# Decoder layer on eight cores: the second batch's keys and first query group projected as plain fp32, directly behind the first batch's

## The chip, the cores and the metric

The kernel runs on all eight cores of one Trainium2 chip. Each core takes two of the sixteen batches and every weight; nothing is exchanged between cores. The metric is the device time in microseconds of the slowest core, the median of several executions. Below, an engine is named PE (matmul), PEld (its weight loads), DVE (vector), ACT (scalar), POOL (GpSimd) or SP (the sync engine, which only issues transfers here).

## The reference, cut to what matters

The layer is a pre-norm self attention (grouped queries, 32 query heads on 8 key heads, a band mask and a sink), a cross attention to a context, and eight experts with a router. Only the beginning matters here:

```
h = layernorm(x)                      # x: 128 tokens x 256 of each batch
proj = h @ W_qkv                      # 256 x 3072: 2048 for q, 512 for k, 512 for v
q, k, v = split(proj)
q, k = rope(q), rope(k)               # half of each head's columns is turned, the other half has angle 0
attn = softmax(mask(q k^T / 8), with sink) v
x = x + attn @ W_out
... cross attention ...
... experts ...
```

`W_qkv` is cut into six chunks of 256 x 512: `k`, `q0`, `q1`, `q2`, `q3`, `v`, in this order (`PROJ`). Keys and first query group are the chunks 0 and 1.

## The kernel before, in words

Each engine runs one program written out by hand; semaphores join them, and the order of calls in each program is the order of the work. Two batches b = 0 and b = 1 go through four self attention units each (`u` = 0 to 3, unit n = 4 b + u) and then two cross attention units each (n = 8 to 11), and then the experts. The two batches overlap: while the first one's units run, the second one's projections are interleaved.

**Two ways to project** (`project`, L455). For b = 0 a chunk is used as it landed, in plain fp32: two matmuls (one for each half of the 256 inputs, `DC` = 2) of `xn_whole` with the chunk in `stage`, L471. The records show each of these fp32 matmuls twice, so a chunk is "x4". For b = 1 the chunk has been split into a high and a low part of a faster type (`big_w_hi`, `big_w_lo`), and so have the tokens (`xn_t_hi`, `xn_t_lo`): six matmuls, L429 (hi x hi), L437 (lo x hi) and L441 (hi x lo). The split of a chunk is one copy on ACT (`split` L1259, L1266; for chunks 4 and 5 on POOL, L1564) and one subtraction on DVE (`split` L950, L948).

**After a projection**: ACT copies the unturned half of the columns with the norm's scale (`take_plain`, L1292) into `roped`; DVE multiplies the other half by cosine and sine (`rotate`, L971) into `rot`; DVE or POOL adds the parts (`add_rotated`, L982 on DVE, L1546 on POOL); PE transposes the result (`turn_qk`, L422); ACT copies it to `k_t` or `q_t` (`take_qk`, L1298 and L1303). Then PE computes the scores of a unit (`scores`, L506), DVE takes masked scores and their peaks (`peaks`, L1002), ACT exponentiates (`exponentials`, L1331), DVE inverts the sums (`inverse_sums`, L1020), POOL normalises (`normalise`, L1536), PE transposes (`turn_weights`, L422), DVE or ACT copies (`take_weights`), and PE weighs the values (`weigh_values`, L550) and projects out (`project_out`, L429, L431, L441).

**Banks and buffers.** `BANKS` and `TURNS` list who uses the two PSUM banks for projections and the two for transposes, in turns; PE waits for the reader of the use before the last. `roped` has three buffers.

**Transfers.** SP issues all weights in one queue. The six chunks of `W_qkv` go to the six `stage` buffers; chunks 6 to 9 (`W_out`) and 10 to 15 (experts) follow into the same buffers, each after its former content has been split and used (`load_chunk`, L358). `wq_sb`, the weights of the cross attention's queries, lies over `big_w_lo`; its first half covers the low parts of the chunks `k` and `q0`, so SP waits with it (L400, issue at L401) until the second batch's `q0` is projected. Behind it in SP's queue stand the last chunk of `W_out`, `wo_sb` (2 MB) and the first expert chunk; then a wait for the second batch's `q2`, and the second half of `wq_sb`, the next expert chunks and `wkckv_sb`. The first half of `wq_sb` is read by `fold_inputs(0)`, the L617 matmuls, which PE runs after `weigh_values(1)`; its second half by `fold_inputs(2)`.

PE's program around the change, before: turn_norm(0), project k, project q0, turn k, project q1, turn q0, project q2 with scores(0) in the middle, turn q1, project q3, scores(1), turn_norm(1), turn q2, project v, fold_queries(0), scores(2), turn q3, **project(1, k)**, turn_weights(0), fold_queries(1), **project(1, q0)**, scores(3), weigh_values(0), turn_weights(1) with fold_keys(0) in the middle, **turn(1, k)**, turn(1, q0), project(1, q1), fold_keys(1), project_out(0), scores(4), weigh_values(1), fold_inputs(0), turn(1, q1), project(1, q2), turn_weights(2), ...

Of the kernel before, what the change touches and what calls it, by code (L numbers as in the profile page):

```python
# [21 lines left out]
F32 = mybir.dt.float32  # L22
# [29 lines left out]
ROPE_BUF = {"k": 0, "q0": 1, "q1": 2, "q2": 0, "q3": 2}  # L52
ROPE_BEFORE = {"k": 3 - NROPE, "q0": 1 - NROPE, "q1": 4 - NROPE, "q2": 0, "q3": 2}
# [12 lines left out]
TURNS = [("ln", 0), ("k", 0), ("q0", 0), ("q1", 0), ("ln", 1), ("q2", 0), ("q3", 0), ("p0", 0), ("p1", 0),  # L66
# [5 lines left out]
BANKS = [("proj", 0, s) for s in range(6)] + [  # L72
    ("proj", 1, 0), ("proj", 1, 1), ("b", 0), ("proj", 1, 2), ("b", 1),
# [5 lines left out]
def decoder_layer(nc, x, ctx, wqkv, wout, sink, wqr_t, wkr_t, wkcq_t, wq, wkckv, wo_t, router, norm_w,  # L79
                  experts, ident, mask, rope, rope_c, tri, out):  # L80
    with ExitStack() as stack:
# [50 lines left out]
        xn_whole = sb("xn_whole", [P, DC, P])  # L132
# [19 lines left out]
        roped = [sb(f"roped{i}", [P, 8, 4, 16]) for i in range(3)]  # L152
        fold_b = [over("fold_b0", [P, 512], F32, "xn", 0), over("fold_b1", [P, 512], F32, "roped1", 0)]
# [44 lines left out]

        w_hi, qkv_lo, wout_lo, expert_lo = [sem(f"w_{x}") for x in ("hi", "qkv_lo", "wout_lo", "expert_lo")]
# [47 lines left out]
        def split_hi(k):  # L247

            if k in POOL_HI:
                return w_hi_pool, POOL_HI.index(k) + 1  # L250
            return w_hi, k + 1 - sum(p < k for p in POOL_HI)

        def split_lo(k):

            if k < SPLIT_OUT:
                return qkv_lo, k + 1
# [29 lines left out]
        def wait_proj_bank(pe, *item):  # L286
# [7 lines left out]
            elif kind == "proj":  # L294
                pe.wait_ge(rot_done, NROPE * BANKS[i][1] + which + 1)
# [61 lines left out]
        def _(sp):  # L357
            def load_chunk(k, src):  # L358
                if k >= NSTAGE:

                    sp.wait_ge(*split_lo(k - NSTAGE))
                    if k - NSTAGE < NPROJ:
                        sp.wait_ge(projected, k - NSTAGE + 1)
# [36 lines left out]
            sp.wait_ge(projected, NPROJ + PROJ.index("q0") + 1)  # L400
# [5 lines left out]
            sp.wait_ge(projected, NPROJ + PROJ.index("q2") + 1)  # L406
# [13 lines left out]
        def _(pe):  # L420
# [34 lines left out]
            def project(b, what, between=nothing):  # L455
                seq = PROJ.index(what)
                wait_proj_bank(pe, "proj", b, seq)
                if b == 0:
                    pe.wait_ge(xn_t_ready, 1)
                    place, loaded = landing(seq)  # L460
# [5 lines left out]
                    for c in range(DC):  # L466
# [4 lines left out]
                        last = nc.tensor.matmul(proj_bank("proj", b, seq)[:], xn_whole[:, c, :], chunk[:, c, :],  # L471
# [3 lines left out]
                if seq == 0:  # L475
# [6 lines left out]
            def turn_qk(b, what):  # L482
                pe.wait_ge(roped_done, b * NROPE + ROPED.index(what) + 1)
# [1231 lines left out]
```

## Time and profile before

| what | us |
|---|---|
| median of three executions | 141.97 (141.45 to 142.67) |
| the profiled execution | 143.19 |
| its span on the slowest core, core 5 | 141.5 |
| spans of the eight cores | 138.2 to 141.5 |
| PE busy, core 5 | 128.6 (91% of the span) |
| DVE, ACT, POOL busy | 100.6, 95.1, 65.6 |

The span is the time from the first to the last instruction on a core; the profiled execution took 1.7 us more than its longest span. All times of rows are microseconds from the start of the span of the core named. "Busy" of PE is drawn from modelled ends of pipelined matmuls, so that neighbouring records overlap; the start of the next record tells better how long a group held PE. The text in square brackets behind a row is idle time of its engine just before it, and who ended it.

### The profile page before, as it was taken

What the parts mean: (1) busy time and instruction counts of PE and PEld (TensorE: products, weight loads), DVE (VectorE), ACT (ScalarE), POOL (GpSimd) and SP (SyncE); (2) the same over time, 40 slices, a digit from 0 to 9 for tenths busy, and PEclk for the clock granted to TensorE, in tenths of its full rate; (3) what the DMA queues carried; (4) which work ended last, traced back from release to release, by engine and by line L of the source; (5) the groups of instructions that cost most, each with busy time, mean ns of one, the idle gap of its engine ahead of it and who ended that gap; (6) DMA issues with size and microseconds to landing.
All of it is one profiled execution on the core that took longest, in us unless ns stands there. A gap on an engine that the chain in (4) does not pass through costs nothing.

```text
span 141.5 us, 2997 instructions; the slowest of 8 cores (138.2 to 141.5 us)
## 1 busy us (share of the span) xinstructions
PE 128.6 (91%) x938; PEld 93.7 (66%) x938; DVE 100.6 (71%) x429; ACT 95.1 (67%) x298; POOL 65.6 (46%) x91
## 2 busy tenths in 40 slices
PE   0279989999999979999999999999999999999992
PEld 0123355487689667786968696774979756798782
DVE  0827489999697984646699260874984979799771
ACT  4115556999979488969969699689466577325330
POOL 4002240342999954995958699922305040600000
PEclk9999999999999999999999999999999999999999
DMA  4899999990099967999100000000000000000011
GB/s 113 141 274 306 289 245 268 285 330 35 0 250 310 385 248 229 237 272 392 65 0 5 0 0 5 0 2 0 5 2 0 0 0 0 5 2 0 0 37 37
DMA packets 6351, 16.89 MB, mean 119 GB/s; under 512 B 1472, under 2 KB 3136, under 8 KB 5952
## 3 DMA queue, kind: packets, MB, share of 16 engines
q1 hardware_dynamic: 6048, 16.54, 40.1%
q10 hardware_dynamic: 288, 0.16, 0.4%
q8 instruction: 7, 0.11, 0.3%
q14 instruction: 8, 0.07, 0.1%
HBM read 16.44 MB, written 0.26 MB: 118 GB/s over the span
## 4 chain that ended last, share of the span: by engine, by line
PE 53%; DVE 22%; POOL 6%; DMA 6%; ACT 5%; issue 5%; SPq 1%; DVEq 0%; ACTq 0%; POOLq 0%
PE turn_ps L422 9%; PE score_ps L506 6%; DMA stage<-in_wqkv 6%; PE pair_ps L550 6%; DVE probs L1002 5%; PE pair_ps L429 5%; PE proj_ps L471 4%; PE pair_ps L441 4%; PE pair_ps L431 4%; PE proj_ps L654 4%; PE proj_ps L639 3%; POOL wout_lo L1557 3%; DVE big_w_lo L948 2%; ACT probs L1331 2%; PE proj_ps L617 2%
## 5 line engine op out<-in xcount | busy, mean ns | idle before, releaser
L1331 ACT ACTIVATE probs<-probs,neg_peak 128x129 f32<-128x129 f32 (+1 forms) x96 | 37.3, 395 | 0.9 <-DVE neg_peak L1002 0.9
L1536 POOL TENSOR_TENSOR probs<-probs,inv_sum 128x1024 f32<-128x1024 f32 (+2 forms) x16 | 23.0, 1445 | 25.6 <-DVE inv_sum L1020 25.6
L1331 ACT ACTIVATION_READ_ACCUMULATOR probs<-probs,neg_peak 128x1 f32 x96 | 18.5, 193 | 0.0
L1002 DVE CUSTOM_DVE_ANT_0 probs<-score_ps,mask_sb,probs 128x128 f32<-128x128 f32 x64 | 18.2, 346 | 0.0
L1557 POOL TENSOR_TENSOR big_w_lo<-stage,big_w_hi 128x256 fp32r<-128x256 f32 x24 | 16.7, 737 | 2.9 <-ACT big_w_hi L1266 2.9
L422 PE MATMUL turn_ps<-ident_sb,probs 128*128 128x128 f32 x112 | 16.6, 278 | 1.5 <-ACT q_t L1303 0.7
L471 PE MATMUL proj_ps<-stage,xn_whole 128*128 128x512 f32 x24 | 15.2, 759 | 2.5 <-DMA stage<-in_wqkv 2.5
L422 PEld LDWEIGHTS turn_ps<-ident_sb,probs 128*128 128x128 f32 x112 | 12.5, 141 | 7.1 <-issue 3.1
L506 PEld LDWEIGHTS score_ps<-k_t,q_t 64*128 64x128 f32 x192 | 11.6, 187 | 3.6 <-issue 2.0
L506 PE MATMUL score_ps<-k_t,q_t 64*128 64x128 f32 x192 | 13.9, 285 | 0.0
L1266 ACT ACTIVATE big_w_hi<-stage 128x1024 fp32r<-128x1024 f32 x10 | 10.3, 1052 | 4.1 <-DMA stage<-in_wqkv 4.1
L1557 POOL TENSOR_TENSOR wout_lo<-stage,wout_hi 128x256 fp32r<-128x256 f32 x16 | 12.2, 796 | 1.7 <-ACT wout_hi L1266 1.7
L948 DVE TENSOR_TENSOR head_out_lo<-pair_ps,head_out_hi 128x512 fp32r<-128x512 f32 x12 | 8.2, 685 | 6.5 <-ACT head_out_hi L1356 6.5
L948 DVE TENSOR_TENSOR big_w_lo<-stage,big_w_hi 128x1024 fp32r<-128x1024 f32 x6 | 8.3, 1389 | 3.2 <-ACT big_w_hi L1266 3.2
L1356 ACT ACTIVATE head_out_hi<-pair_ps 128x512 fp32r<-128x512 f32 x12 | 7.1, 594 | 5.0 <-PE pair_ps L550 5.0
L471 PEld LDWEIGHTS proj_ps<-stage,xn_whole 128*128 128x128 f32 x24 | 4.9, 233 | 8.1 <-issue 3.5
L971 DVE SCALAR_TENSOR_TENSOR rot<-proj_ps,ln_also,rope_sb 128x256 f32<-128x256 f32 x16 | 7.0, 477 | 4.0 <-ACT roped L1292 4.0
L1350 ACT ACTIVATE probs_t<-turn_ps 128x512 f32<-128x512 f32 x11 | 6.6, 596 | 3.7 <-PE turn_ps L422 3.7
L429 PE MATMUL pair_ps<-wout_hi,head_out_hi 128*128 128x256 f32 x32 | 8.6, 302 | 0.0
L550 PE MATMUL pair_ps<-probs_t,v_n 128*64 128x512 f32 x32 | 8.6, 614 | 0.0
L1546 POOL TENSOR_TENSOR roped<-rot 128x128 f32<-128x128 f32 x12 | 5.3, 458 | 6.6 <-DVE rot L971 6.6
L422 PEld LDWEIGHTS turn_ps<-ident_sb,roped 128*128 128x128 f32 x40 | 4.5, 143 | 5.4 <-DVE roped L982 2.6
(154 smaller groups left out, 300.7 us busy)
## 6 DMA issues: line engine op xcount, KB each, us to landing
stage<-in_experts SPq DMA_DIRECT2D x6, 512.0 KB, 12.6
stage<-in_wqkv SPq DMA_DIRECT2D x5, 512.0 KB, 11.6
stage<-in_wout SPq DMA_DIRECT2D x4, 512.0 KB, 10.2
wq_sb<-in_wq SPq DMA_DIRECT2D x2, 1024.0 KB, 7.7
wo_sb<-in_wo_t SPq DMA_DIRECT2D x1, 2048.0 KB, 13.6
wkcq_sb<-in_wkcq_t SPq DMA_DIRECT2D x2, 384.0 KB, 10.9
wkcq_sb<-in_wkcq_t SPq DMA_DIRECT2D x6, 128.0 KB, 11.0
stage<-in_wqkv SPq DMA_DIRECT2D x2, 256.0 KB, 7.0
```

The source lines that it names most:

```text
L422: return nc.tensor.transpose(dst, src, ident_sb[:])
L429: nc.tensor.matmul(ps, left[0], right[0], start=start and i == 0, stop=False)
L471: last = nc.tensor.matmul(proj_bank("proj", b, seq)[:], xn_whole[:, c, :], chunk[:, c, :], start=c == 0, stop=c == DC - 1)
L506: last = nc.tensor.matmul(score_ps[j][:, m * P:(m + 1) * P], queries_of(n)[rows_j, m, :], k_t[b][rows_j, u, :], start=True, stop=True)
L550: last = nc.tensor.matmul(pv_ps[j * HD:(j + 1) * HD, :], values, probs_t[j][:], start=True, stop=True)
L948: return nc.vector.tensor_tensor(dst, whole, hi.bitcast(F32), ALU.subtract)
L1002: last = nc.vector.tensor_tensor_reduce(out=rows[buf][:, h, 1:P + 1], in0=score_ps[half][:, i * P:(i + 1) * P], in1=(mask_sb if masked els ...
L1266: nc.scalar.activation(split_place(k)[0], place, ACT.Copy).then_inc(w_hi, 1)
L1331: last = nc.scalar.activation(rows[buf][:, h, 0:count], rows[buf][:, h, 1:1 + count], ACT.Exp, bias=neg_peak[:, buf, h:h + 1], scale=-1.0, ...
L1356: nc.scalar.activation(flat(head_out[n % 2][0]), pv_ps, ACT.Copy).then_inc(o_hi, 1)
L1536: last = nc.gpsimd.tensor_tensor(probs[n % 4][:, part, :], probs[n % 4][:, part, :], inv_sum[:, n % 4, part][:, :, None].to_broadcast([P, ...
L1557: last = nc.gpsimd.tensor_tensor(lo[:, cols], landing(k)[0][:, cols], hi[:, cols].bitcast(F32), ALU.subtract)
```

## The change

The second batch's `k` and `q0` take the plain way of the first batch: two fp32 matmuls on the chunk as it landed. PE transposes the second batch's tokens inside the first projection, and projects (0, k), (1, k), (0, q0), (1, q0) in this order. Chunks 0 and 1 are not split any more, on ACT or on DVE; the remaining four are. The tokens of the second batch get one more copy on ACT (`xn_whole[1]`), their split parts are made early as well, and the additions behind the rotations of (1, k) and (1, q0) go from POOL to DVE. There is a fourth `roped` buffer, which lies over `big_w_lo`, and `xn_whole[1]` lies over `big_w_hi`. For that reason the first half of `wq_sb` waits for the transposition of (1, q0), where it waited for its projection. Stage buffers 0 and 1 are free once the second batch's projection is done, without a wait for a split. The diff at its core:

```diff
+PROJ_ORDER = [(b, what) for what in PROJ[:2] for b in range(2)] + [(b, what) for b in range(2) for what in PROJ[2:]]
+ROPE_ORDER = [item for item in PROJ_ORDER if item[1] != "v"]
+QK_ORDER = [(0, "k"), (0, "q0"), (1, "k"), (0, "q1"), (0, "q2"), (0, "q3"), (1, "q0"), (1, "q1"), (1, "q2"), (1, "q3")]
+ROPE_BUF = dict(zip(ROPE_ORDER, [0, 1, 2, 3, 0, 1, 2, 0, 2, 0]))
...
-BANKS = [("proj", 0, s) for s in range(6)] + [
-    ("proj", 1, 0), ("proj", 1, 1), ("b", 0), ("proj", 1, 2), ("b", 1),
+BANKS = [("proj", b, s) for s in range(2) for b in range(2)] + [("proj", 0, s) for s in range(2, 6)] + [
+    ("b", 0), ("proj", 1, 2), ("b", 1),
...
-        xn_whole = sb("xn_whole", [P, DC, P])
+        xn_whole = [sb("xn_whole", [P, DC, P]), over("xn_second", [P, DC, P], F32, "big_w_hi", 0)]
...
+        roped.append(over("roped3", [P, 8, 4, 16], F32, "big_w_lo", 0))
...
         @block.sync: load_chunk
-                    sp.wait_ge(*split_lo(k - NSTAGE))
+                    if k > NSTAGE + 1:
+                        sp.wait_ge(*split_lo(k - NSTAGE))
                     if k - NSTAGE < NPROJ:
-                        sp.wait_ge(projected, k - NSTAGE + 1)
+                        sp.wait_ge(projected, projected_at(0 if k > NSTAGE + 1 else 1, PROJ[k - NSTAGE]))
...
-            sp.wait_ge(projected, NPROJ + PROJ.index("q0") + 1)
+            sp.wait_ge(qk_turned, turned_at(1, "q0"))
             sp.dma_start(wq_sb[:, 0:8], wq[:, 0:8]).then_inc(ld_wq[0], 16)
...
         @block.tensor
-            project(0, "k")
+            project(0, "k", lambda: turn_norm(1))
+            project(1, "k")
             project(0, "q0")
             turn_qk(0, "k")
+            project(1, "q0")
             project(0, "q1")
             turn_qk(0, "q0")
+            turn_qk(1, "k")
             project(0, "q2", lambda: scores(0))
             turn_qk(0, "q1")
             project(0, "q3")
             scores(1)
-            turn_norm(1)
...
-            project(1, "k")
             turn_weights(0)
             fold_queries(1)
-            project(1, "q0")
             scores(3)
             weigh_values(0)
             turn_weights(1, [("b", 0)])
-            turn_qk(1, "k")
             turn_qk(1, "q0")
...
         @block.vector
-            split(0)
+            take_tokens(1)
             rotate(0, "k")
             add_rotated(0, "k")
+            rotate(1, "k")
+            add_rotated(1, "k")
             rotate(0, "q0")
             add_rotated(0, "q0")
-            split(1)
+            rotate(1, "q0")
+            add_rotated(1, "q0")
             rotate(0, "q1")
...
-            take_tokens(1)
             split(3)
             split(4)
             peaks(2)
             inverse_sums(1)
-            rotate(1, "k")
             take_weights(0, both=True)
-            rotate(1, "q0")
...
         @block.scalar
             take_tokens(0)
-            split(0)
+            take_tokens(1)
             take_plain(0, "k")
-            split(1)
+            take_plain(1, "k")
             take_plain(0, "q0")
+            take_plain(1, "q0")
             take_qk(0, "k")
             split(2)
             take_plain(0, "q1")
             take_qk(0, "q0")
+            take_qk(1, "k")
             split(3)
...
         @block.gpsimd
             normalise(1)
-            add_rotated(1, "k")
             split(SPLIT_OUT)
-            add_rotated(1, "q0")
             split(SPLIT_OUT + 1)
```

## Rows read from the trace of the kernel before

**Rows 1.** The longest core: span and granted TensorE clock.

```profile
core 5: 141.5 us, clock 1.000
```

**Rows 2.** Windows: length, then each engine's busy time (x instructions), PEclk, DMA share, GB/s.

```profile
10.06:15.43 5.37, 5.37 (x8) 2.23 (x9) 2.63 (x5) 2.48 (x3) 0.83 (x4) 1.00 1.02 311
20.93:34.35 13.42, 13.11 (x114) 8.80 (x116) 13.22 (x66) 11.80 (x46) 2.77 (x4) 1.00 0.85 247
52.00:54.00 2.00, 1.76 (x15) 1.76 (x16) 1.19 (x3) 1.55 (x6) 1.79 (x3) 1.00 0.29 78
...
52.24:109.26 57.02, 57.02 (x464) 44.02 (x464) 36.44 (x174) 46.16 (x151) 37.52 (x49) 1.00 0.25 76
```

**Rows 3.** Chain that ended last, in order of time: start, length, what.

```profile
34.16 0.12 DVE inv_sum L1020
34.35 1.90 POOL probs L1536
```

**Rows 4.** PE's timeline from the first weights to the first scores.

```profile
10.06 5.33 PE L471 MATMUL proj_ps<-stage,xn_whole 128*128 128x512 f32 x6 [1.04 <-DMA stage<-in_wqkv]
15.67 1.88 PE L471 MATMUL proj_ps<-stage,xn_whole 128*128 128x512 f32 x4
18.24 0.66 PE L422 MATMUL turn_ps<-ident_sb,roped 128*128 128x128 f32 x4 [0.69 <-DVE roped L982]
19.69 1.16 PE L506 MATMUL score_ps<-k_t,q_t 64*128 64x128 f32 x16
```

**Rows 5.** The page's groups: splits; busy us, mean ns of one, idle before.

```profile
L1266 ACT ACTIVATE big_w_hi<-stage 128x1024 fp32r<-128x1024 f32 x10 | 10.3, 1052 | 4.1 <-DMA stage<-in_wqkv 4.1
L948 DVE TENSOR_TENSOR big_w_lo<-stage,big_w_hi 128x1024 fp32r<-128x1024 f32 x6 | 8.3, 1389 | 3.2 <-ACT big_w_hi L1266 3.2
```

**Rows 6.** PE's timeline from the second batch's keys to the second unit's weights.

```profile
31.26 0.72 PE L429 MATMUL proj_ps<-big_w_hi,xn_t_hi 128*128 128x512 f32 x2
32.75 1.03 PE L422 MATMUL turn_ps<-ident_sb,probs 128*128 128x128 f32 x8
38.03 1.08 PE L550 MATMUL pair_ps<-probs_t,v_n 128*64 128x512 f32 x4
40.86 0.60 PE L422 MATMUL turn_ps<-ident_sb,roped 128*128 128x128 f32 x4
41.80 0.63 PE L422 MATMUL turn_ps<-ident_sb,roped 128*128 128x128 f32 x4 [0.34 <-POOL roped L1546]
```

**Rows 7.** DVE's timeline: the tokens' low part, and the first unit's weights.

```profile
28.78 0.42 DVE L948 TENSOR_TENSOR xn_t_lo<-turn_ps,xn_t_hi 128x256 fp32r<-128x256 f32 x1
35.33 1.28 DVE L1037 COPY probs_t<-turn_ps 128x512 f32<-128x512 f32 x2
```

**Rows 8.** PE's timeline from the first reader of wq_sb on.

```profile
48.07 1.03 PE L617 MATMUL proj_ps<-wq_sb,fold_b 128*64 128x256 f32 x8
49.03 0.66 PE L422 MATMUL turn_ps<-ident_sb,roped 128*128 128x128 f32 x4
52.24 0.66 PE L422 MATMUL turn_ps<-ident_sb,probs 128*128 128x128 f32 x4 [0.72 <-ACT q_t L1303]
```

**Rows 9.** SP's timeline on core 5: the first half of wq_sb is issued.

```profile
37.04 0.33 SPq L401 DMA_DIRECT2D wq_sb<-in_wq  x1
```

**Rows 10.** wq_sb's first half, issue to landing, cores 5, 1 and 0.

```profile
DMA to landing us min/median/max: 7.6/7.6/7.6
DMA to landing us min/median/max: 7.8/7.8/7.8
DMA to landing us min/median/max: 5.1/5.1/5.1
```

**Rows 11.** Expert chunks, issues in 38.35:40, then in 51.5:51.9; last number issue to landing.

```profile
stage<-in_experts SPq DMA_DIRECT2D x1, 512.0 KB, 14.8
stage<-in_experts SPq DMA_DIRECT2D x1, 512.0 KB, 10.3
```

**Rows 12.** ACT's timeline: copies of the first two expert chunks.

```profile
64.26 1.99 ACT L1266 ACTIVATE big_w_hi<-stage 128x1024 fp32r<-128x1024 f32 x2
```

More of the change, by code:

```diff
@@ L50, with projected_at, rope_at, turned_at @@
 NPROJ, NROPE = len(PROJ), len(ROPED)
-ROPE_BUF = {"k": 0, "q0": 1, "q1": 2, "q2": 0, "q3": 2}
-ROPE_BEFORE = {"k": 3 - NROPE, "q0": 1 - NROPE, "q1": 4 - NROPE, "q2": 0, "q3": 2}
+PROJ_ORDER = [(b, what) for what in PROJ[:2] for b in range(2)] + [(b, what) for b in range(2) for what in PROJ[2:]]
+ROPE_ORDER = [item for item in PROJ_ORDER if item[1] != "v"]
+QK_ORDER = [(0, "k"), (0, "q0"), (1, "k"), (0, "q1"), (0, "q2"), (0, "q3"), (1, "q0"), (1, "q1"), (1, "q2"), (1, "q3")]
+ROPE_BUF = dict(zip(ROPE_ORDER, [0, 1, 2, 3, 0, 1, 2, 0, 2, 0]))
+def projected_at(b, what):
+    return PROJ_ORDER.index((b, what)) + 1
+def rope_at(b, what):
+    return ROPE_ORDER.index((b, what))
+def turned_at(b, what):
+    return QK_ORDER.index((b, what)) + 1
+def turned_before(b, what):
+    earlier = [item for item in ROPE_ORDER[:rope_at(b, what)] if ROPE_BUF[item] == ROPE_BUF[b, what]]
+    return turned_at(*earlier[-1]) if earlier else 0
 SPLIT_OUT, SPLIT_FFN, NSPLIT = 6, 10, 16
@@ L250, in split_hi @@
                 return w_hi_pool, POOL_HI.index(k) + 1
-            return w_hi, k + 1 - sum(p < k for p in POOL_HI)
+            return w_hi, k - 1 - sum(p < k for p in POOL_HI)
         def split_lo(k):
             if k < SPLIT_OUT:
-                return qkv_lo, k + 1
+                return qkv_lo, k - 1
             return (wout_lo, k - SPLIT_OUT + 1) if k < SPLIT_FFN else (expert_lo, k - SPLIT_FFN + 1)
@@ L294, in wait_proj_bank @@
             elif kind == "proj":
-                pe.wait_ge(rot_done, NROPE * BANKS[i][1] + which + 1)
+                pe.wait_ge(rot_done, rope_at(BANKS[i][1], PROJ[which]) + 1)
             else:
@@ L470, in project @@
                             between()
-                        last = nc.tensor.matmul(proj_bank("proj", b, seq)[:], xn_whole[:, c, :], chunk[:, c, :],
+                        last = nc.tensor.matmul(proj_bank("proj", b, seq)[:], xn_whole[b][:, c, :], chunk[:, c, :],
                                                 start=c == 0, stop=c == DC - 1)
@@ L1279, in take_plain @@
                 seq = PROJ.index(what)
-                act.wait_ge(projected, b * NPROJ + seq + 1)
+                act.wait_ge(projected, projected_at(b, what))
                 act.wait_ge(scale_ready, 1)
@@ L1294, in take_qk @@
             def take_qk(b, what):
-                act.wait_ge(qk_turned, b * NROPE + ROPED.index(what) + 1)
+                act.wait_ge(qk_turned, turned_at(b, what))
                 ps = turn_bank(what, b)
@@ L1421, in _ @@
             exponentials(0, lambda: take_plain(0, "q3"), lambda: take_plain(0, "q2"))
-            take_tokens(1)
             take_qk(0, "q2")
@@ L1427, in _ @@
             split(SPLIT_OUT)
[L1428 removed]
+            exponentials(2, nothing)
             fold_g_out(1)
[L1430 removed]
             split(SPLIT_OUT + 1)
```

44 lines of the change are left out of this document (22 added, 22 removed), and 2 rows, old and new, of the table TURNS.

## The prediction

> **What bounds the kernel now.** I read the cores first: core 5 is the longest, 141.5 us [rows 1], and the shortest ends at 138.2. Then the windows of core 5. From 52.24 to 109.26 PE is busy for 57.02 of 57.02 us [rows 2]: there a shift of PE's start is a shift of the end, and other engines' time is worth nothing. The change removes no work from that stretch, so everything is decided by when PE reaches its start, the transposition at 52.24 [rows 8]. From 20.93 to 34.35 DVE is busy 13.22 of 13.42 us and PE 13.11 [rows 2]: two full engines side by side. The chain goes through DVE there, from the first scores to the inverse sums of unit 1 at 34.16, and then through POOL, the normalisation of that unit [rows 3], a split of a W_out chunk and the additions, to the 0.34 us wait at 41.80 [rows 6]. So PE's queue itself reached that point only 0.34 us early; POOL was no real bound. At the beginning PE waits for the first chunk until 10.06 and from there is nearly gapless: 0.69 us of idle before 18.24 is all that the change can fill before the first scores at 19.69 [rows 4].
>
> **Pace of the early matmuls.** Six records of L471 take 5.33 us from 10.06, 0.89 each; four take 1.88 from 15.67 with the tail of the last [rows 4], 0.43 each without it. The window prints a granted clock of 1.00 for both [rows 2], the 2.4 GHz level, but the first pace is that of 1.2 GHz. A plain chunk thus costs 1.7 us once PE is fast, and twice that before about 15 us.
>
> **The change, part by part.**
>
> *Front.* Before scores(0), PE gets four new pieces: project(1, k) and project(1, q0), four starts of 0.43, 1.71 each; turn(1, k), 0.66 in such a row [rows 4] less an overlap of 0.22 with what follows, 0.44; and turn_norm(1), half as many transpositions at half the pace, 0.44. Together 4.30 at the fast pace. Whether (1, k) itself runs slowly does not change this, if the slow pace ends at the same time as before: it then takes the slow slot that (0, q0) had, and (0, q0) runs fast. The 0.69 of idle is filled. I take 0.1 more off for tails: 4.30 - 0.69 - 0.1 = +3.5 us for scores(0), 19.69 to 23.2. Bounds: 2.6 if another 0.9 of issue gaps closes as well; 5.2 if all of (1, k) is added at the slow pace (+1.7). Hidden beside it, at nothing: ACT's two token copies, DVE's two rotations and two additions more (cover: PE's own 4.3 us, while ACT loses two splits of 1.05 and DVE two of 1.39 [rows 5]; without that cover about 2 us). The second batch's tokens are there early: PE waits for them nowhere. A POOL cast can block one of DVE's additions for about 1 us; PE wants (0, q0) 2 us after it, so nothing.
>
> *Middle, DVE.* From peaks(0) to the inverse sums of unit 1 DVE has no idle to speak of, and loses only take_tokens(1), 0.34 to the start of the next record [rows 7]; splits 0 and 1 stood ahead of peaks(0), where DVE waited. So 34.16 + 0.12 becomes 34.28 + 3.5 - 0.34 = 37.44.
>
> *Middle, PE.* Removed between 20.9 and 41.8: turn_norm(1) 0.44, project(1, k) 31.26 to 32.75 = 1.49 [rows 6], project(1, q0) the same with its tail, 1.6, turn(1, k) 0.44 and the wait of 0.34. Together 4.3, so PE's own queue would be 0.8 us early; but it now waits for DVE. weigh_values(0) needs both copies of the weights, 1.28 us [rows 7], which follow the inverse sums directly now that rotate(1, k) is gone: 37.44 + 1.28 = 38.7 against 38.03 before [rows 6], +0.7. From there to turn(1, q0) PE had 41.80 - 38.03 = 3.77 with turn(1, k), 0.5, and the wait, 0.44 of gap in starts; now 2.83: turn(1, q0) begins at 41.6, **-0.2 us**. POOL's normalisation of unit 1 ends at 37.5 + 1.9 = 39.4, PE's turn_weights(1) wants it at 39.7: just hidden; POOL's two additions go, and its W_out split ends earlier than before.
>
> *The wait that is added.* SP's issue of the first half of wq_sb at 37.04 [rows 9] waited for project(1, q0); now it waits for turn(1, q0), PE's last piece before project(1, q1): 41.6 + 0.5 + 0.1 = 42.2, 5.2 us later. The transfer lands 7.6 us after issue on this core [rows 10], at 49.8. Its reader, L617, stood at 48.07 [rows 8] and is wanted at 47.9 now. From turn(1, q0)'s end to L617 PE has 48.07 - 42.4 = 5.7 us of other work, and 7.6 + 0.1 does not fit in it: **a stall of 1.9 us** wherever the earlier steps put it. Behind it in PE's queue: L617 0.96, turn(1, q1) 0.41, project(1, q2) 1.48, half of turn_weights(2) 0.44, the first of them the distance 49.03 - 48.07 [rows 8]; together 3.3. PE comes to the transposition that stood at 52.24 at 49.8 + 3.3 = 53.1. Before, it had waited 0.72 there for ACT's query copy [rows 8], so part of the stall takes the place of that wait. Sum: 53.1 - 52.24 = **+0.9 us**, carried to the end.
>
> The Trainium skill, "DMA: Bandwidth & Descriptors", section on the anatomy of one DMA, gives a fit of about 2 us plus the bytes over 436 GB/s. For this 1 MB it would be an estimate of 4.4 us, less than the 5.7 of cover, and the stall would be nil: by that rule the sum is -0.2 us. The trace disagrees on core 5, 7.6 us, and with eight cores loading at once I go by it; core 0's 5.1 is nearer to the rule [rows 10].
>
> *Later transfers.* Behind wq_sb in the queue move the last W_out chunk, wo_sb and the first expert chunk: the last of them landed 14.8 after its issue [rows 11], at 53.2, now at 58.4; nobody wants it before ACT at 64.26 [rows 12]. The second expert chunk landed at 51.5 + 10.3 = 61.8 [rows 11]; between 52 and 54 the transfers were at a share of 0.29 [rows 2], so 1.4 us of idle is used up first, and it moves by 5.2 - 1.4 = 3.8 to 65.6. ACT wants it at 65.3 + 0.9 = 66.2. Hidden, by 0.6 us. The second half of wq_sb stands just ahead of it and is wanted after 65 as well, so it is in time.
>
> **Sum.** The profiled execution took 143.19 with a span of 141.5. +0.9 makes 142.4 and 144.1. It was 1.2 above the median of 141.97, so the forecast for the median is **142.9 us**. Other cores have less early idle (+0.4) but start earlier than core 5, and end at about 141; core 5's kind stays the slowest.
>
> **Rivals.**
> - *The transfer lands in time* (0.20). Core 0 had it in 5.1 us [rows 10]: 47.3, before L617 wants it. Then -0.2 us: 141.8. Against it: cores 5 and 1 with 7.6 and 7.8 [rows 10], and the slowest core counts. The rule of the skill's DMA page is this case.
> - *The front costs little* (0.08). If closed gaps make scores(0) only 2.6 late, and the transfer lands in time, PE saves 0.8 to 1.1, at best its 4.3 less what plain fp32 costs more: 140.9, with early-start luck 140.4. For it: ACT and DVE are relieved by 4.9 us in all [rows 5]. Against it: both waited where they are relieved.
> - *The later transfers are late too* (0.17), the other side. Place: ACT's copy of the second expert chunk after 64.26 [rows 12]. It decides from 0.6 us more delay in the queue. ACT then delays the values' and queries' copies that PE takes at 66 to 68, 1 us or so: 143.9 to 144.3. For it: a margin of 0.6 us beside landings that differ by 2.7 us between cores [rows 10]. Against it: it needs more delay than the queue's own shift.
> - *Slow pace for the whole of (1, k)* (0.08): +1.7 in front instead of nothing, 144.5. It decides if the slow pace lasts longer because of what PE now does. Against it: PE is as full as before from 10.06 on.
> - That the change does not do what it says is excluded by the program order in the diff.
>
> **How the numbers follow.** The forecast has 0.47, and its own range 142.0 to 143.9, from landings of 6.6 to 8 us and a front of 3.0 to 4.2. 1% is 1.42 us, about what can be told from no change: faster is below 140.55, slower above 143.39. The forecast gives 0.33 to within and 0.14 to slower, the first rival 0.19 and 0.01 to faster, the second 0.05 faster and 0.03 within, the last two 0.25 slower. Faster 0.06, within 0.55, slower 0.39. The range for 8 in 10 goes from 141.3, under the in-time case, to 144.3, and leaves out the slow pace and the cheap front.
>
> **What would show it.** Scores(0) at 23 (23.2 by the sum; under 22 or above 24.5 refutes the front). The inverse sums of unit 1 near 37.4. The wq_sb issue near 42.2, right behind turn(1, q0). L617 with idle of about 2 us before it, released by the wq_sb transfer; no such idle and the step is wrong. The wait for q_t at the transposition behind it gone. From there to the last self attention unit PE full, and ACT's expert copies with no wait for a transfer. The prediction is wrong if PE reaches that transposition before 52 on core 5's kind, or if PE has a new wait behind it.

## The result: 145.55 us, slower than forecast

The changed kernel takes 145.55 us (median of 4 runs, 145.03 to 146.59) beside 142.18 for the kernel before on the same chip (4 runs, 141.45 to 142.67). The ratio is 1.025, interval 1.0177 to 1.0324. The forecast was 142.9 with a range up to 144.3: wrong in size, on the slow side. The profiled execution took 145.59 with a longest span of 143.9, so it stands at the median. In the four executions of the changed kernel the time is the longest span plus 1.7 to 2.0 us, so the slowest core decides.

The cores of the profiled execution, span and mean granted clock:

```profile
core 0: 140.3 us, clock 1.000
core 1: 142.8 us, clock 1.000
...
core 3: 143.9 us, clock 0.988
core 4: 142.4 us, clock 0.988
core 5: 138.4 us, clock 1.000
...
core 7: 143.0 us, clock 1.000
```

5.5 us lie between the shortest and the longest, where it was 3.3 before, and the two cores whose clock is not 1.000 are new. One cause must act on some cores and not on others.

PE's timeline of core 3, with the lines of the changed kernel: L446 is the transposition, L497 the plain projection, L532 the scores, L576 weigh_values, L643 fold_inputs, the first reader of wq_sb.

```profile
8.93 0.69 PE L446 MATMUL turn_ps<-ident_sb,xn 128*128 128x128 f32 x2 [0.65 <-DMA stage<-in_wqkv]
11.12 2.40 PE L497 MATMUL proj_ps<-stage,xn_second 128*128 128x512 f32 x4
15.51 1.88 PE L497 MATMUL proj_ps<-stage,xn_second 128*128 128x512 f32 x4
20.78 1.16 PE L532 MATMUL score_ps<-k_t,q_t 64*128 64x128 f32 x16
...
38.17 1.08 PE L576 MATMUL pair_ps<-probs_t,v_n 128*64 128x512 f32 x4 [1.24 <-ACT fold_g L1385]
41.01 0.60 PE L446 MATMUL turn_ps<-ident_sb,roped 128*128 128x128 f32 x4
49.82 1.97 PE L643 MATMUL proj_ps<-wq_sb,fold_b 128*64 128x256 f32 x8 [2.41 <-DMA wq_sb<-in_wq]
51.72 1.12 PE L446 MATMUL turn_ps<-ident_sb,roped 128*128 128x128 f32 x4
```

The two L497 rows with xn_second are the added projections, (1, k) and (1, q0). Two waits stand out: 1.24 us for ACT's fold_g before weigh_values(0), which stood without any idle at 38.03 before [rows 6], and 2.41 for the wq_sb transfer. And L643 itself takes 1.97 us where the same eight matmuls took 1.03 [rows 8].

The chain that ended last, same core, from 33.5 us on, in order of time (start, length, what):

```profile
33.51 0.95 ACT wout_hi L1289
34.46 3.09 ACT probs L1356 x16
37.55 0.49 ACT fold_g L1385
38.04 0.14 issue
38.17 1.08 PE pair_ps L576 x4
...
41.64 8.05 DMA wq_sb<-in_wq
49.68 0.14 issue
49.82 1.97 PE proj_ps L643 x8
```

Before, the chain in this stretch ran through DVE's inverse sums and POOL's normalisation [rows 3]. Now it runs through ACT's queue, then through PE to turn(1, q0), then through the transfer that the added wait holds back. These are the two places of the loss.

One core is one sample, so this is the same by core. All times are on each core's own clock, in us; "stall" is PE's idle before the first reader of wq_sb; "full" is the start of weigh_values(2), from where PE is nearly gapless to the end.

| core | scores(0) before / after | turn(1, q0) before / after | wq_sb issue after | its landing before / after | stall after | full before / after |
|---|---|---|---|---|---|---|
| 0 | 17.57 / 20.69 | 39.73 / 40.92 | 41.55 | 5.1 / 5.2 | 0 | 52.69 / 54.2 |
| 1 | 18.24 / 21.52 | 40.66 / 41.74 | 42.37 | 7.8 / 6.9 | 1.28 | 53.41 / 55.81 |
| 2 | 17.17 / 20.11 | 39.58 / 40.33 | 40.97 | 6.6 / 5.2 | 0 | 52.34 / 53.6 |
| 3 | 17.8 / 20.78 | 39.92 / 41.01 | 41.64 | 7.1 / 8.0 | 2.41 | 53.43 / 57.73 |
| 4 | 18.39 / 19.68 | 40.51 / 39.9 | 40.53 | 5.4 / 7.6 | 1.96 | 54.06 / 56.25 |
| 5 | 19.69 / 18.73 | 41.8 / 38.96 | 39.59 | 7.6 / 5.1 | 0 | 55.34 / 52.22 |
| 6 | 17.41 / 20.71 | 39.95 / 40.93 | 41.56 | 7.4 / 5.1 | 0 | 52.87 / 54.15 |
| 7 | 16.39 / 21.88 | 38.5 / 42.14 | 42.77 | 5.3 / 7.6 | 1.91 | 51.99 / 56.85 |

Scores(0) differ by 3 us between the cores of one execution, in either kernel, with when each core's first chunk arrives; so cores are compared by distances within each. From scores(0) to turn(1, q0) it is 22.2 us on the mean before and 20.2 after, on every core of it: the middle became 2.0 us shorter, 3.7 were forecast. Scores(0) themselves begin 2.7 us later on the mean (17.8 to 20.5). That leaves PE 0.7 us late at turn(1, q0), where -0.2 was forecast. One execution is a small sample of this: with the kernels below that have the same front and middle (e2 as before; e1, e4 and e5 as changed), scores(0) are 3.1 us later and turn(1, q0) 1.0. Behind it come the stalls, on four cores of eight.

Why the clock of two cores fell is in the windows of core 3: length, busy time of PE, PEld, DVE, ACT and POOL (x instructions), the granted clock, DMA share, GB/s.

```profile
46.00:48.00 2.00, 1.41 (x12) 0.41 (x8) 1.93 (x10) 1.22 (x2) 1.77 (x4) 1.00 1.32 190
48.00:50.00 2.00, 0.18 (x2) 0.21 (x4) 2.00 (x14) 1.56 (x9) 1.53 (x3) 0.93 0.66 260
50.00:52.00 2.00, 2.00 (x10) 0.92 (x10) 0.26 (x2) 0.32 (x3) 1.66 (x1) 0.50 1.14 483
52.00:54.00 2.00, 2.00 (x9) 1.75 (x9) 0.00 (x0) 1.02 (x2) 0.24 (x1) 0.72 1.06 393
```

PE sat idle for 2.41 us, and then the granted clock was 0.50, the 1.2 GHz level, for all of 50 to 52. Cores 3 and 4 (stalls of 2.41 and 1.96) need 7.9 and 8.0 us from L643 to weigh_values(2); cores 1 and 7 (1.28 and 1.91, clock at 1.00 throughout) need 6.4. The fall costs 1.5 us on top of the stall, on the core that it hits. The total pays less: core 7, which had no fall, ends at 143.0, only 0.9 before core 3. And one of the four executions had no core with a mean clock under 0.995 and still took 145.03. The Trainium skill, "TensorE: Matmul & The Clock Gate", section "HAM oscillation — how this bites in real kernels", describes this course: PE waits for a DMA, the clock is taken back, and the next tile starts cold. In kind, this trace agrees.

A third, smaller loss is on core 1: first ACT's waits there (us in total, times, longest), then PE's timeline.

```profile
ACT big_w_hi L1289 <- DMA stage<-in_experts: 1.2, 1, 1.2
```

```profile
69.83 0.66 PE L446 MATMUL turn_ps<-ident_sb,probs 128*128 128x128 f32 x4 [1.29 <-ACT q_t L1328]
```

The second expert chunk is late for ACT (also by 0.5 and 0.6 on cores 2 and 6), ACT's query copy is late in turn, and PE waits 1.29 us. That is the third rival, mechanism and place, though core 1 (142.8 us) is not the longest.

### The profile page after: what moved, and what is told of

It reads as the page before. It is cut to its first block, busy times and chain, and to the rows that moved or that the text cites. A ratio compares the mean times of both kernels' runs of the same rounds, so it can differ in the third digit from the quotient of the medians.

```text
span 143.9 us, 2985 instructions; the slowest of 8 cores (138.4 to 143.9 us)
## 1 busy us (share of the span) xinstructions
PE 129.4 (90%) x934; PEld 93.9 (65%) x934; DVE 99.8 (69%) x431; ACT 93.9 (65%) x297; POOL 63.6 (44%) x87
## 4 chain that ended last, share of the span: by engine, by line
PE 58%; DVE 15%; DMA 11%; ACT 9%; issue 3%; POOL 1%; SPq 1%; DVEq 0%; ACTq 0%; POOLq 0%
PE turn_ps L446 11%; PE proj_ps L497 7%; PE pair_ps L576 6%; DMA wq_sb<-in_wq 6%; PE score_ps L532 5%; ACT probs L1356 5%; DMA stage<-in_wqkv 5%; PE pair_ps L453 4%; PE proj_ps L680 4%; PE pair_ps L465 4%; PE pair_ps L455 4%; PE proj_ps L643 3%; DVE probs L1027 3%; PE proj_ps L665 3%; ACT stage L1419 2%
## 5 line engine op out<-in xcount | busy, mean ns | idle before, releaser
L1581 POOL TENSOR_TENSOR big_w_lo<-stage,big_w_hi 128x256 fp32r<-128x256 f32 x24 | 16.7, 737 | 2.9 <-ACT big_w_hi L1289 2.9
L446 PE MATMUL turn_ps<-ident_sb,probs 128*128 128x128 f32 x112 | 16.6, 278 | 1.3 <-ACT q_t L1328 0.5
L446 PEld LDWEIGHTS turn_ps<-ident_sb,probs 128*128 128x128 f32 x112 | 12.4, 141 | 6.8 <-issue 3.1
L497 PE MATMUL proj_ps<-stage,xn_whole 128*128 128x512 f32 x24 | 13.6, 680 | 0.7 <-DMA stage<-in_wqkv 0.7
L532 PE MATMUL score_ps<-k_t,q_t 64*128 64x128 f32 x192 | 13.9, 285 | 0.0
L532 PEld LDWEIGHTS score_ps<-k_t,q_t 64*128 64x128 f32 x192 | 11.6, 187 | 3.4 <-issue 1.8
L576 PE MATMUL pair_ps<-probs_t,v_n 128*64 128x512 f32 x32 | 8.6, 614 | 1.2 <-ACT fold_g L1385 1.2
L1062 DVE COPY probs_t<-turn_ps 128x512 f32<-128x512 f32 x8 | 5.3, 673 | 5.9 <-PE turn_ps L446 5.9
L1570 POOL TENSOR_TENSOR roped<-rot 128x128 f32<-128x128 f32 x8 | 3.5, 452 | 12.2 <-DVE rot L996 12.2
L1289 ACT ACTIVATE big_w_hi<-stage 128x1024 fp32r<-128x1024 f32 x8 | 8.2, 1056 | 0.0
L455 PE MATMUL pair_ps<-wout_lo,head_out_hi 128*128 128x256 f32 x32 | 7.9, 279 | 0.0
L1027 DVE DVE_READ_ACCUMULATOR2_ANT neg_peak<- 128x1 f32 x96 | 7.8, 82 | 0.0
```

What stands on the lines that cost most here:

```text
L446: return nc.tensor.transpose(dst, src, ident_sb[:])
L455: nc.tensor.matmul(ps, left[0], right[1], start=False, stop=False)
L532: last = nc.tensor.matmul(score_ps[j][:, m * P:(m + 1) * P], queries_of(n)[rows_j, m, :], k_t[b][rows_j, u, :], start=True, stop=True)
L576: last = nc.tensor.matmul(pv_ps[j * HD:(j + 1) * HD, :], values, probs_t[j][:], start=True, stop=True)
L1027: last = nc.vector.tensor_tensor_reduce(out=rows[buf][:, h, 1:P + 1], in0=score_ps[half][:, i * P:(i + 1) * P], in1=(mask_sb if masked els ...
L1289: nc.scalar.activation(split_place(k)[0], place, ACT.Copy).then_inc(w_hi, 1)
```

## The experiments

Theory A: the loss is the added wait on SP alone (late wq_sb, then the clock). Theory B: the front and the middle lose by themselves, since what plain fp32 adds in front is given back only in part. The first two runs take one each.

**e1: the change without its wait.** roped3 moves to another free place, so that the transfer may go as soon as (1, q0) is projected.

```
-        roped.append(over("roped3", [P, 8, 4, 16], F32, "big_w_lo", 0))
+        roped.append(over("roped3", [P, 8, 4, 16], F32, "big_w_hi", 4096))
...
-            sp.wait_ge(qk_turned, turned_at(1, "q0"))
+            sp.wait_ge(projected, projected_at(1, "q0"))
```

> The changed kernel, but the fourth roped buffer lies over the high parts (4 KB into big_w_hi), so the first half of wq_sb waits only for projection (1, q0), which is now over at about 17 us; SP issues it near 27. Theory A (the added wait costs, by the stall before L617, the low clock behind it and the late expert chunks): no core has a stall at L617, the granted clock stays 1.00, no wait of ACT for an expert chunk; 145.5 falls by about 3 us to 142.2 to 142.8, against the kernel before 1.000 to 1.005. Rival B (the early projections themselves cost it): 144.5 or more.

Measured: 143.94 us, ratio 1.0089 (1.0043 to 1.0134). No core stalls on wq_sb, every clock of the profiled execution is 1.000, ACT waits for no expert chunk. Still it is 1.3 us slower than before. PE's waits on core 3:

```profile
PE pair_ps L576 <- ACT fold_g L1385: 1.2, 1, 1.2
PE turn_ps L446 <- ACT q_t L1328: 1.0, 2, 0.5
```

The wait for fold_g is there on all eight cores, at 1.23 to 1.25 us, as in the changed kernel. So both theories hold a part, and B's is about 1.3 us.

**e2: the wait alone, in the kernel before.**

```
-            sp.wait_ge(projected, NPROJ + PROJ.index("q0") + 1)
+            sp.wait_ge(qk_turned, NROPE + ROPED.index("q0") + 1)
```

> The kernel before, with one line changed: SP's issue of the first half of wq_sb waits for the transposition of (1, q0) and not for its projection; nothing else moves. Theory A: issue 5.3 us later (about 42.5 on a core like core 5), L617 stalls by 1 to 2.5 us on those cores whose transfer takes 7 us or more, on some of them the granted clock falls to 0.5 behind it; 1.5 to 3 us slower than before (ratio 1.010 to 1.022). Rival B: less than 0.5 us slower.

Measured: 144.56 us, ratio 1.0142 (1.0079 to 1.0206), +2.0 us. Five cores stall: 1.30, 2.11, 1.29, 0.53 and 1.39 us. Core 3 is the longest, with 142.8 us and a mean clock of 0.988. Its PE timeline, then its windows:

```profile
48.62 1.97 PE L617 MATMUL proj_ps<-wq_sb,fold_b 128*64 128x256 f32 x8 [2.11 <-DMA wq_sb<-in_wq]
```

```profile
46.00:48.00 2.00, 0.52 (x4) 0.00 (x0) 2.00 (x13) 0.73 (x2) 2.00 (x4) 1.00 0.83 182
48.00:50.00 2.00, 1.38 (x8) 0.92 (x8) 1.63 (x10) 1.52 (x8) 0.44 (x2) 0.67 1.15 481
50.00:52.00 2.00, 2.00 (x10) 1.38 (x7) 0.00 (x0) 0.92 (x2) 1.61 (x1) 0.50 0.95 389
```

The same 1.97 for the eight matmuls and the same 0.50, with none of the change's arithmetic. On cores 1, 4 and 6 ACT waits 0.8 to 1.1 for an expert chunk. So one waited-for semaphore brings the stall, the fall of the clock and the late chunk by itself. From L617 to weigh_values(2) core 3 needs 8.0 us and the four other stalled cores 6.4, as in the changed kernel. But the clock is not what makes e2 slow as a whole: two of its four executions had no core under 0.995 and took 144.16 and 144.64, beside 144.48 and 144.89 of the two that had.

1.3 and 2.0 add up to 3.3, and the change as a whole measures 3.4. By their intervals the three are 0.6 to 1.9, 1.1 to 2.9 and 2.5 to 4.6 us, so the sum closes well, and a further term of half a microsecond would not be seen.

**e4: e1, but the transfer issued as late as in the kernel before.** e1 also issued wq_sb earlier than before (at 24 to 28 us where it was 34 to 37), which could have helped or hurt.

```
-            sp.wait_ge(projected, projected_at(1, "q0"))
+            sp.wait_ge(g_done, 2)
```

> As e1, but SP waits with wq_sb for fold_queries(1), about 35.7 us, which is close to where the kernel before issued it. Tells whether e1 is good because the added wait is gone or because the transfer is far earlier than ever. Theory A: no stall and no low clock, like e1 within 0.4 us. If an early start of the whole queue is worth something of its own, e1 is faster than this by more than 0.5 us.

Measured: 143.58 us, ratio 1.0084 (1.0052 to 1.0116), issue at 34 to 37, no stall. From scores(0) to the first reader of wq_sb it is 26.48 us in both. So the early issue is worth nothing that these runs can tell, and e1's 1.3 us are those of front and middle alone.

**e3: e1 with ACT's copy of fold_g drawn forward**, between the two halves of unit 2's exponentials, where it stood behind all of them. It tells whether the 1.24 us are the lost part of the gain.

```
-            exponentials(2, nothing)
-            fold_g_out(1)
+            exponentials(2, lambda: fold_g_out(1))
```

> As e1, and on ACT the copy of the second folded product (fold_g_out(1)) stands in the middle of unit 2's exponentials and not behind them. In the changed kernel PE waits 1.24 us on every core for this copy before weigh_values(0). Theory: that wait is ACT's queue and nothing else; DVE's weight copies are ready about 1.2 us earlier, so PE comes 0.9 to 1.2 us earlier to turn(1, q0) and the kernel is about 1 us faster than e1 (141.2 to 141.8). Rival: POOL's normalisation or DVE's peaks of unit 3 end next, gain under 0.3 us.

Measured: 143.81 us, ratio 1.0109 (1.0029 to 1.0188), no gain over e1. The wait did go: weigh_values(0) begins 16.1 us after scores(0), where it was 17.4. PE's timeline of core 3 at unit 2's second transposition, in e3:

```profile
50.63 0.65 PE L446 MATMUL turn_ps<-ident_sb,probs 128*128 128x128 f32 x4 [1.15 <-ACT q_t L1328]
```

and the same piece in e1:

```profile
49.55 0.66 PE L446 MATMUL turn_ps<-ident_sb,probs 128*128 128x128 f32 x4 [0.49 <-ACT q_t L1328]
```

The wait for ACT's query copy grew by 0.66, and to weigh_values(2) it is 33.3 us instead of 33.5: of 1.3 us won at weigh_values(0) 1.1 were given back. The wait removed was a symptom: PE got there sooner and then waited longer for the same engine's next result.

**e7: e3 with DVE's router weights ahead of the rotation of (1, q1)**, so that the query copy's input is not behind it.

```
-            rotate(1, "q1")
             router_weights()
+            rotate(1, "q1")
```

> As e3, and on DVE the router's weights are made ahead of rotate(1, q1) and not behind it, in the idle time in which DVE waits for ACT's copy of (1, q1). Theory: in e3 the gain of the early copy came back as a longer wait of PE for q_t at the first transposition of unit 2 (1.2 us in place of 0.5), and that wait is DVE's queue (router weights 2.4 us, then fold_b, then peaks(4)). With 1 us of idle filled, q_t comes 1 us earlier, time 1 us lower than e3 (142.6 to 143.0). Rival: ACT's own queue sets it, gain under 0.3 us.

Measured: 143.55 us, ratio 1.0071 (1.0028 to 1.0114). The wait fell from 1.2 to 0.8 only, and from scores(0) to weigh_values(2) it is 33.3 us in both; no gain can be told.

**e12: e4 with ACT's W_out split behind unit 2.** Theory E: ACT's queue alone bounds the middle, so taking a split of 1.05 us out of it ahead of the exponentials gives weigh_values(0) about 1 us back.

```
-            split(SPLIT_OUT)
             exponentials(2, nothing)
             fold_g_out(1)
+            split(SPLIT_OUT)
```

> As e4 (the changed kernel with wq_sb issued as early as before, no other edit), and ACT's copy of the first W_out chunk stands behind unit 2's exponentials and fold_g_out(1) and not ahead of them. Theory E (the front's delay is not won back in the middle because ACT's queue is full from unit 1's exponentials to fold_g_out(1)): PE's wait of 1.24 us before weigh_values(0) shrinks to 0.3 or less, PE's L617 comes 0.8 to 1.0 us sooner after scores(0) than in e4 (26.5 us there), and the time is 0.3 to 0.9 us lower than e4 (142.7 to 143.3). Rival: the wait is kept by another engine; L617 stays 26.5 us behind scores(0).

Measured: 144.46 us, ratio 1.0168 (1.0112 to 1.0223), slower than e4 by 0.8%, where a gain was expected; that is beyond the two intervals taken together (0.2% to 1.5%), on different chips. PE's wait for fold_g only went from 1.24 to 1.06. ACT's timeline on core 2:

```profile
34.68 0.40 ACT L1356 ACTIVATE probs<-probs,neg_peak 128x129 f32<-128x129 f32 x1 [0.67 <-DVE neg_peak L1027]
...
37.78 0.57 ACT L1385 ACTIVATE fold_g<-pair_ps 128x512 f32<-128x512 f32 x1
38.25 1.99 ACT L1289 ACTIVATE wout_hi<-stage 128x1024 fp32r<-128x1024 f32 x2
```

With the split gone ACT reached unit 2's exponentials early and waited 0.67 us for DVE's peaks. And POOL, which takes the low parts of the splits, got the first chunk late and normalised unit 2 behind both:

```profile
39.38 5.59 POOL L1581 TENSOR_TENSOR wout_lo<-stage,wout_hi 128x256 fp32r<-128x256 f32 x8 [1.54 <-ACT wout_hi L1289]
44.92 1.90 POOL L1560 TENSOR_TENSOR probs<-probs,inv_sum 128x1024 f32<-128x1024 f32 x1
```

Scores(0) began at 21.27 on this core, so that is 23.7 us behind them; in e4 it was 23.0 (43.14, scores(0) at 20.11). DVE's router weights beside it took 1.93 us instead of 1.14, its peaks of unit 4 came late, and ACT waited 1.68 us for them where it was 0.45. PE's two waits for the query copy grew from 1.0 to 2.2 us in sum. Theory E falls: ACT, when relieved, shows a DVE that is nearly as late.

**e5: work for PE in the stall.** The changed kernel with eight plain 128x128 matmuls ahead of the wait for wq_sb, whose results are thrown away. It asks whether the clock is a cost of its own.

```
+                if t == 0:
+                    for _ in range(8):
+                        nc.tensor.matmul(proj_bank("at", t)[:, 0:P], ident_sb[:], ident_sb[:], start=True, stop=True)
                 pe.wait_ge(ld_wq[t // 2], 16)
```

> The changed kernel with eight more fp32 matmuls of 128x128 (result thrown away) on PE ahead of the wait for wq_sb at fold_inputs(0): PE stands idle there only for what the stall is longer than their 1.7 us. Theory C (the granted clock of 0.50 behind the stall comes from PE's idle time in it): no core shows a clock under 1.00 after L643, the median falls by 0.5 to 1.5 us against the changed kernel. Rival: the low clock is a matter of chance or of the transfers; it appears on one core or more as before, and the time stays at 145.5.

Measured: 144.97 us, ratio 1.0164 (1.0102 to 1.0226). PE's timeline of core 0:

```profile
47.77 2.05 PE L641 MATMUL proj_ps<-ident_sb 128*128 128x128 f32 x16
50.04 1.08 PE L646 MATMUL proj_ps<-wq_sb,fold_b 128*64 128x256 f32 x8 [0.22 <-DMA wq_sb<-in_wq]
```

All eight clocks are 1.000, and the longest span is 142.6 where it was 143.9, although the filler costs each core that had no stall 2.1 us at L646 and 1.4 at weigh_values(2). (The profiled execution is the fastest of the four.) Of the 32 core spans of its four executions none has a mean clock under 0.997; in the changed kernel 5 of 32 are at 0.988. (The eight matmuls stand as sixteen records.) The slowest landing here took 8.4 us and PE still waited 0.72 for it; with the filler's 2 us that would have been a stall of about 2.7, longer than any above. Together with e1 and e4, without a stall and without a low clock in any span, this speaks for PE's idle time as the cause of the fall here. What it costs a core is the difference of 7.9 and 6.4 us above; e5 does not measure it, as the filler costs something itself. The two ratios' intervals overlap, so the gain in total time is not shown.

**e6, e8: matmuls before the first tokens.** The first projections run slowly [rows 4], in both kernels. e6 gives the kernel before eight idle matmuls at its start and two behind the first transposition; e8 gives e7 the same. Their results are thrown away.

```
-WARM = (0, 0)
+WARM = (8, 2)
```

> The kernel before with eight idle-time matmuls (result thrown away) on PE ahead of the first transposition and two behind it, to see what sets the end of the slow pace. In the kernel before, the matmuls of L471 run at half pace until 12.2 to 14.5 us, in the changed one, which fills the gap at 9 us with two transpositions, until 9.5 to 13. Theory D (the end of the slow pace depends on how full PE was before): pace fast from about 8 us, scores(0) 1 to 2.5 us earlier, time lower by 1 to 2 us (140 to 141.3). Rival: the slow pace ends when it did, time the same.

> As e7, with the idle-time matmuls of e6 at the start. By theory D scores(0) is another 1 to 1.5 us earlier than in e7 and the time falls as much, to about 141.5; by its rival it is that of e7.

Measured: e6 142.05 us, ratio 0.996 (0.9927 to 0.9992); e8 142.51, ratio 0.9964 (0.9911 to 1.0017). In e6 scores(0) come at 15.6 to 16.7, 1.6 us earlier, but only 0.6 reach the end, for two reasons. The first is in the windows of core 3:

```profile
8.00:10.00 2.00, 1.41 (x2) 0.50 (x2) 0.28 (x1) 1.06 (x1) 0.00 (x0) 0.64 1.04 269
10.00:12.00 2.00, 2.00 (x3) 0.84 (x3) 1.67 (x3) 1.30 (x2) 0.00 (x0) 0.51 1.02 310
```

PE has the first half of the first chunk, then idles for the second, and the granted clock is at 0.64 and 0.51 in the work behind. 21 of 72 core spans of e6 have a mean clock under 0.995, against 6 of 512 of the kernel before. The second is on core 4, its longest:

```profile
26.48 2.16 PE L585 MATMUL pair_ps<-wkcq_sb,wqr_sb 128*64 128x128 f32 x32 [2.32 <-DMA wkcq_sb<-in_wkcq_t]
```

PE reaches fold_queries(0) before its weights, wkcq_sb, have landed. Six cores of e6 wait for them, 0.3 to 2.3 us, and behind the longest wait the clock falls once more. In the kernel before the same wait is at most 0.2 (in e2, with the same front, 1.2 on one core). A front that is faster than the transfers behind it gains only up to them.

**e9, e10: the same, with six more such matmuls between the two halves.** e9 is e6, e10 is e8, each with

```
+                        if seq == 0 and c == 1 and b == 0:
+                            keep_busy(6)
```

> As e6 (the kernel before with idle-time matmuls at the start), and six more of them (1.3 us at full pace) between the two halves of the first projection, where PE waits for the second half of the first chunk. In e6 the granted clock fell back to 0.5 at about 9 us on two cores after an idle time of about 2 us. Theory D: no fall on any core, scores(0) at 16 to 17 us on all, 0.3 to 1 us faster than e6. Rival: the fillers only delay the cores whose chunk comes early; no gain over e6.

> As e8 (second batch early, no added wait, copy and router weights moved, start filled) with the same six matmuls between the halves. Theory: like e8 or up to 0.7 us faster, 141.5 to 142.3; if the early projections are worth anything once the start is fast, it is faster than e9. By the ledger of the traces so far (+3.0 us before scores(0), about 1.9 us back by unit 2) it is 0.5 to 1 us slower than e9.

Measured: e9 141.4 us, ratio 0.9868 (0.9797 to 0.9938); e10 141.39, ratio 0.9929 (0.9884 to 0.9973), with 3 of 72 spans at a lower clock. Both beat both kernels. But the kernel before, with the gap filled, is as good as the changed one with it: the intervals give no difference, so no gain is shown for the change. That e9 beats e6 is not shown either: its ratio rests on three executions, 140.28 to 141.86, and a fourth took 142.97. In e9 six cores wait for wkcq_sb, 0.8 to 2.3 us, the longest again with a fall of the clock behind it; in e10, whose scores(0) come 3 us later, none does. The order of these transfers was left as it is, so what the kernel before could gain with them earlier stays untested.

**e11: e10 with the W_out split behind unit 2's exponentials.**

```
-            split(SPLIT_OUT)
             exponentials(2, lambda: fold_g_out(1))
+            split(SPLIT_OUT)
```

> As e10, and ACT's copy of the first W_out chunk stands behind unit 2's exponentials and not ahead of them. Theory E (from scores(0) on the changed kernel is bound by ACT's queue): the exponentials of unit 2 end 0.95 us earlier and with them DVE's and PE's next steps; PE waits less for q_t at unit 2, 0.3 to 0.9 us faster than e10. Rival: the copy is then late for POOL's split, and project_out(0) waits: slower than e10.

Measured: 140.88 us, ratio 0.9889 (0.9843 to 0.9935), no span of 80 at a lower clock. PE's waits on core 6, its longest:

```profile
PE turn_ps L446 <- ACT probs_t L1368: 1.2, 1, 1.2
PE turn_ps L446 <- DVE roped L1009: 0.7, 1, 0.7
PE turn_ps L446 <- ACT q_t L1330: 0.5, 1, 0.5
```

There is no wait for fold_g, and 1.2 us stand in another place of ACT's queue. Whether it is better than e9 or e10 is inside the intervals.

## Why the prediction was wrong, step by step

**What bounds the kernel: right.** From weigh_values(2) to the end it is some 86.1 us in both kernels on undisturbed cores, so a shift at PE's full stretch is a shift of the end.

**The front: right in kind, too high.** +3.5 forecast, +2.7 on the mean of this trace and +3.1 over those with the same front (2.6 was the lower bound). By the starts of the matmuls, the slow pace ends at about 9 to 14 us with the change, where it was 12 to 15 before; I had taken it to end at the same time. The fourth rival, a slow (1, k) on top, did not occur. By the sign that I had set, the front is refuted in this execution: its latest core has scores(0) at 21.88, under 22. That sign was an absolute time taken from one late core (19.69), while the cores of one execution differ by 3 us.

**DVE's middle: nearly right.** The inverse sums of unit 1 came 14.39 us after scores(0) where 14.47 stood before on core 5; the 0.34 us of the tokens' low part that I took off showed up as 0.1.

**PE's middle: the first step that failed.** I wrote that weigh_values(0) needs both copies of the weights, 15.5 us after scores(0). On core 3 they were there: DVE's copies end at 36.51 and PE's idle began at 36.93. It started at 38.17, 17.4 us after scores(0), since it needs ACT's second fold_g as well (`pe.wait_ge(g_out, 2)` in weigh_values). I never priced that wait. ACT's timeline of the changed kernel, core 3:

```profile
33.41 1.05 ACT L1289 ACTIVATE wout_hi<-stage 128x1024 fp32r<-128x1024 f32 x1
34.36 0.40 ACT L1356 ACTIVATE probs<-probs,neg_peak 128x129 f32<-128x129 f32 x1
...
37.44 0.59 ACT L1385 ACTIVATE fold_g<-pair_ps 128x512 f32<-128x512 f32 x1
```

and the row in the kernel before, core 5, that would have told it:

```profile
36.71 0.59 ACT L1360 ACTIVATE fold_g<-pair_ps 128x512 f32<-128x512 f32 x1
```

It began 17.0 us after scores(0) and ended at 37.30, and PE took it at 38.03 [rows 6]. In the changed kernel PE starts 0.14 behind the copy's end, so of these 0.73 us 0.6 were slack. My sum put PE there 2.8 us sooner by the distance from scores(0), nearly five times the slack. ACT itself came 0.36 us sooner (16.66 after scores(0)), and I take it that the work it lost stood mostly where it had waited. 0.6 and 0.36 are what weigh_values(0) gained: 17.4 us after scores(0) instead of 18.3. On core 6 of the kernel before the wait was even visible:

```profile
36.17 1.08 PE L550 MATMUL pair_ps<-probs_t,v_n 128*64 128x512 f32 x4 [0.35 <-ACT fold_g L1360]
```

My rows of PE were those of core 5 alone. The rest of this step was exact: 2.83 us forecast from weigh_values(0) to turn(1, q0), 2.84 measured. So the middle gave back 2.0 us and not 3.7, and turn(1, q0) came at +0.7 (+1.0 over the traces with the same front and middle) and not at -0.2. e1 and e4 price front and middle together at 1.2 to 1.3 us of the total, where the forecast had -0.2: a miss of 1.4 to 1.5. e3 and e12 show that the wait for fold_g is the visible end of an ACT and a DVE that are both about this late: taking it away (e3) or giving ACT 1.05 us (e12) did not make the kernel faster.

**The added wait: right mechanism, mis-sized price.** Issue forecast right behind turn(1, q0), 0.6 us after its start: measured 0.63. Landing 7.6 forecast: 6.9 to 8.0 on the four cores that stalled, 5.1 to 5.2 on the others. Stall 1.9 forecast: 1.28 to 2.41. The wait for q_t that the stall was to replace is gone on the four cores that stalled and is 0.5 on the others. I priced the step at +1.1 in total (from -0.2 to +0.9), and e2 measures +2.0 (1.1 to 2.9). A term that I had put at nothing is the granted clock behind the stall, 1.5 us on the cores that it hits; I had priced L617 at its 0.96 before [rows 8] and had not asked what PE's idle does to the matmuls behind. It explains the longest core of both profiled executions. It does not explain the whole difference, as executions without a fallen clock are nearly as long; there the late expert chunk is a candidate, but none of them was profiled, and the rest of the 0.9 us stays open. I had also taken core 5's kind to stay the slowest: in the changed kernel core 5 is the shortest and core 3, which waited longest, the longest.

**The rivals.** *The transfer lands in time* (0.20) happened on four cores and could not decide, as slow landings are not spread by chance (below). *The later transfers are late too* (0.17) did happen, on three cores, by 0.5 to 1.2 us; its price, about 1 us more, was near (PE's wait grew to 1.29), but it came on top of the forecast and not in its place. I had weighed the rivals as alternatives, and two mechanisms of the same sign were true at once. The range ended at 144.3 for that reason: nowhere did I add them.

The sum, then: +0.9 forecast, +3.4 measured; 1.4 to 1.5 of the miss is front and middle together, where the middle gave back 1.7 less than forecast and the front cost somewhat less; 0.9 is the wait.

## What to carry to other kernels

When work in front of an instruction is removed, list every semaphore that it waits for, and give each its slack in the trace of before; the smallest slack is the gain, and a wait that shows no idle today is the one that is missed. Where a change lets PE wait for a transfer, price the idle time and then the matmuls behind it at the lower granted clock, and look for the cores that pay, as the slowest core is the time. When two engines are nearly equally late, moving one step from one of them may only show the other: look at what each waits for before reordering either. And read every core of the trace of before: a wait that one core shows can be the next bound of all.

## What the runs showed of the hardware

**The clock fell behind short waits.** PE's waits for wq_sb of 1.96, 2.11 and 2.41 us were each followed by matmuls at a granted clock of 0.50, and the eight matmuls took 1.69, 1.97 and 1.97 us instead of 1.03. Behind those of 0.53, 1.28, 1.29, 1.3, 1.39 and 1.91 the clock stayed at 1.00. These are nine waits in two kernels, all in the same place. The length of the wait does not decide it alone: elsewhere the clock fell behind waits of 1.74 (e6), 1.77 (e10), 2.32 (e6) and 2.34 us (e9), and stayed at 1.00, with matmuls at full pace, behind 2.13 (e6) and 2.55 (e8), both in the first 10 us.

**A slow pace under a printed clock of 1.00.** The first plain projections take 0.89 us each instead of 0.43 while the window prints 1.00 [rows 2, 4], in either kernel. Matmuls ahead of them made scores(0) 1.6 us earlier (e6), so the pace depends on what PE did before; what the clock in these records is, stays open.

**A 1 MB landing is fast or slow by the neighbour.** The same transfer with the same issue lands in 4.8 to 6.6 us or in 6.4 to 9.4. Taking the cores as pairs 0 and 1, 2 and 3, 4 and 5, 6 and 7, the core whose issue stands later on its own clock had the slower landing in 30 of 32 pairs of the eight kernels that issue it between 32 and 43 us (before, changed, e2, e4, e5, e6, e9, e12). The two exceptions are pairs with their issues 0.1 and 0.2 us apart. In the table above it is all four pairs of either kernel. The core that is late thus gets the slow transfer, and the forecast's first rival had little chance from the start. In the six kernels that issue it at 23 to 28 us, among other transfers, the landings take 9.4 to 15.5 us, and the later core is the slower one in 7 of 24 pairs only. The Trainium skill, "HBM Reference", section "Specifications (TRN2)", states that the two cores of a domain share its bandwidth, which would make a pair of neighbours the natural unit; that the later one loses is this case's observation, and why it is the later one, no run here shows.
